# Loading the rounded half of the weights by casting GpSimd transfers in an attention and LoRA-expert layer

### What is the reference?

```python
h = _layernorm(x) * (1 + ca) + sa
x = x + ga * attn(h)      # q, k, v, softmax(q k^T / sqrt(128)) v, all heads, then w_o
h = _layernorm(x) * (1 + cb) + sb
x = x + gb * ffn(h)       # top 2 of 8 experts: silu(x1) * x3 with W1, W3, W2 and low-rank A, B of the expert
```

### Which lines change?

Of 28 chunks, heads 0 and 1 and the eight late feed-forward chunks keep ScalarE's rounding. For the other 14 heads and 4 feed-forward chunks (36 pieces) GpSimd issues a second transfer from HBM that casts float32 to fp32r on the way and writes hi directly; the plain copy is loaded as before, and GpSimd's subtraction waits for both. The transfers of a step's pieces are issued one step ahead, those of steps 0 and 1 together before the loop.

```diff
+def by_act(piece):
+    kind, c = piece
+    return ("ffn", c) in LATE_CHUNKS if kind.startswith("ffn") else c < 2
+
+HI_BY_ACT = {p: n for n, p in enumerate([p for p in PIECES if by_act(p)])}
+HI_BY_DMA = {p: n for n, p in enumerate([p for p in PIECES if not by_act(p)])}
+HI_SEMS = 8
...
@@ ScalarE
             def split_hi(piece):
+                if not by_act(piece):
+                    return
...
@@ GpSimd
+            def load_hi(piece):
+                kind, c = piece
+                if kind == "qk":
+                    at_least(pool, proj_ready, BATCHES_BEFORE[max(c - QK_RING + 1, 0)])
+                    at_least(pool, w_lo_ready, AT["qk", c - QK_RING] + 1 if c >= QK_RING else 0)
+                elif kind == "vo":
+                    at_least(pool, o_ready, c - VO_RING + 1)
+                    at_least(pool, w_lo_ready, AT["vo", c - VO_RING] + 1 if c >= VO_RING else 0)
+                _, hi, _ = split_places(piece)
+                cols = {"qk": slice(0, QK), "vo": slice(QK, CHUNK), "ffn left": slice(0, CHUNK // 2), "ffn right": slice(CHUNK // 2, CHUNK)}[kind]
+                n = HI_BY_DMA[piece]
+                if n >= HI_SEMS:
+                    pool.wait_ge(hi_loaded[n % HI_SEMS], 16 * (n // HI_SEMS))
+                nc.gpsimd.dma_start(hi, (ffn if kind.startswith("ffn") else heads)[c, :, cols]).then_inc(hi_loaded[n % HI_SEMS], 16)
+
             def split_lo(piece):
-                pool.wait_ge(w_hi_ready, AT[piece] + 1)
+                if by_act(piece):
+                    pool.wait_ge(w_hi_ready, HI_BY_ACT[piece] + 1)
+                else:
+                    slot, filled = slot_of(piece)
+                    pool.wait_ge(raw_loaded[slot], 16 * (filled + 1))
+                    pool.wait_ge(hi_loaded[HI_BY_DMA[piece] % HI_SEMS], 16 * (HI_BY_DMA[piece] // HI_SEMS + 1))
...
             for piece in PIECES[:4]:
                 split_lo(piece)
+            for piece in PIECES_OF_STEP[0]:
+                load_hi(piece)
             for i in range(NSTEPS):
+                for piece in PIECES_OF_STEP[i + 1] if i + 1 < NSTEPS else []:
+                    if not by_act(piece):
+                        load_hi(piece)
                 if i >= POOL_VALUES + 2:
                     split_values_lo(i - 2)
```

More of the change, by code:

```diff
@@ L296, in layer_kernel @@
         w_hi_ready, w_lo_ready = sem("w_hi_ready"), sem("w_lo_ready")
+        hi_loaded = [sem(f"hi_loaded{n}") for n in range(HI_SEMS)]
         silu_ready_c, mod_ready = sem("silu_c_ready"), sem("mod_ready")
```

### What does the profiler show before the change?

The page is one execution under the profiler, slowest core; times in us unless marked ns, Lnnn a source line. Parts: engine busy times, 40 slices in busy tenths (PEclk is TensorE's granted clock), DMA queues, the critical chain, the costliest instruction groups (busy, mean ns, idle before and its releaser), DMA issues. The chain is left out here.

```text
span 269.1 us, 5326 instructions; the slowest of 8 cores (267.4 to 269.1 us)
## 1 busy us (share of the span) xinstructions
PE 249.1 (93%) x1930; PEld 239.6 (89%) x1930; DVE 191.9 (71%) x399; ACT 145.1 (54%) x387; POOL 143.6 (53%) x152
## 2 busy tenths in 40 slices
PE   6689988899997999999999999896999999999994
PEld 5689977788985999999999999895999999999994
DVE  3165899999999878888897786749466675333365
ACT  2149648766695476776848578372534524322331
POOL 3215575787788364542534525796648753333320
PEclk9689999999997999999999999998999999999999
DMA  6978222407245000022020000204200001000001
GB/s 158 302 243 281 111 82 79 156 1 236 78 128 185 2 4 0 0 80 80 1 78 2 1 2 0 80 7 150 80 0 2 0 4 39 2 0 0 4 1 39
DMA packets 5642, 18.17 MB, mean 68 GB/s; under 512 B 880, under 2 KB 1392, under 8 KB 5488
## 3 DMA queue, kind: packets, MB, share of 16 engines
q1 hardware_dynamic: 5472, 17.84, 20.3%
q10 hardware_dynamic: 144, 0.00, 0.0%
HBM read 17.31 MB, written 0.52 MB: 66 GB/s over the span
## 5 line engine op out<-in xcount | busy, mean ns | idle before, releaser
L1368 POOL TENSOR_TENSOR wsum_lo<-wsum,wsum_hi 128x256 fp32r<-128x256 f32 (+1 forms) x24 | 22.1, 921 | 45.1 <-ACT wsum_hi L834 37.6
L817 ACT ACTIVATE probs<-ps_s,negmax 128x256 f32<-128x256 f32 x64 | 29.9, 475 | 5.5 <-DVE negmax L1041 5.5
L1359 POOL TENSOR_TENSOR qk_lo<-raw_chunk,qk_hi 128x512 fp32r<-128x512 f32 x16 | 22.9, 1433 | 13.4 <-ACT qk_hi L795 13.4
L1041 DVE TENSOR_REDUCE negmax<-ps_s 128x2 f32<-128x512 f32 x32 | 21.3, 684 | 8.2 <-PE ps_s L137 8.0
L1391 POOL TENSOR_TENSOR first_weighted<-glu,weightT 128x256 f32<-128x256 f32 x14 | 11.3, 810 | 28.7 <-DVE glu L1173 28.7
L1359 POOL TENSOR_TENSOR vo_lo<-raw_chunk,vo_hi 128x512 fp32r<-128x512 f32 x16 | 21.1, 1316 | 7.7 <-ACT vo_hi L795 7.7
L1055 DVE SCALAR_TENSOR_TENSOR wsum<-probs,rinv,half_sum 128x256 f32<-128x256 f32 x32 | 20.5, 641 | 3.4
L809 ACT CAST values_hi<-values 128x256 fp32r<-128x256 f32 (+1 forms) x24 | 11.3, 472 | 20.6 <-DVE values L1068 20.6
L1359 POOL TENSOR_TENSOR late_lo<-raw_chunk,late_hi 128x512 fp32r<-128x512 f32 x16 | 22.0, 1393 | 0.0
L1178 DVE TENSOR_TENSOR v_lo<-second_weighted,v_hi 128x256 fp32r<-128x256 f32 x14 | 9.4, 672 | 15.8 <-ACT v_hi L878 15.8
L135 PE MATMUL ps_o<-values_hi,vo_hi 128*128 128x256 f32 x64 | 18.8, 293 | 1.5 <-DVE values_lo L1072 1.2
(11 more groups left out here) (284 smaller groups left out, 1030.4 us busy)
## 6 DMA issues: line engine op xcount, KB each, us to landing
raw_chunk<-heads SPq DMA_DIRECT2D x16, 512.0 KB, 5.3
raw_chunk<-ffn SPq DMA_DIRECT2D x12, 512.0 KB, 3.4
mod_rest_sb<-mod_rest SPq DMA_DIRECT2D x1, 1024.0 KB, 12.6
x_sb<-x_tok SPq DMA_DIRECT2D x2, 256.0 KB, 3.2
mod_first_sb<-mod_first SPq DMA_DIRECT2D x1, 512.0 KB, 7.0
x2T<-x_chan SPq DMA_DIRECT2D x1, 512.0 KB, 14.3
yT<-y_out SPq DMA_DIRECT2D x4, 128.0 KB, 1.9
c_chan_sb<-c_chan ACTq DMA_DIRECT2D x1, 2.0 KB, 3.5
```

What stands on the lines that cost most here:

```text
L817: nc.scalar.activation(probs[:, j, t, :], ps_s[j][:, t * S:(t + 1) * S], ACT.Exp, bias=negmax[:, n:n + 1], accum_out=rowsum[:, n:n + 1]).t ...
L1041: nc.vector.tensor_reduce(negmax[:, j * QT:(j + 1) * QT], ps_s[j][:].rearrange("p (q s) -> p q s", q=QT), AX.X, ALU.max, negate=True).then ...
L1359: nc.gpsimd.tensor_tensor(lo, source, hi.bitcast(F32), ALU.subtract).then_inc(w_lo_ready, 1)
L1368: nc.gpsimd.tensor_tensor(wsum_lo[:, columns(i)], flat[:, columns(i)], wsum_hi[:, columns(i)].bitcast(F32), ALU.subtract).then_inc(wsum_lo ...
```

### How fast was the old version?

| | |
|---|---|
| time, median of 3 runs | 270.44 us (270.29 to 270.81) |
| span of the profiled execution, slowest core | 269.1 us |
| TensorE busy | 249.1 us, 93% |
| VectorE busy | 191.9 us, 71% |
| ScalarE busy | 145.1 us, 54% |
| GpSimd busy | 143.6 us, 53% |
| DMA, hardware queue q1 | 17.84 MB, 20.3% of 16 engines' span |

### What was predicted before the run?

The prediction took VectorE to bound the head steps, with GpSimd's added issues delaying the column-sum split TensorE waits for. It summed 270.4 + 5.5 - 0.9 to about 275 us, range 268.5 to 284.0.

### Did it help?

Run time went up by 6.5%.

The kernel got slower: 288.35 us (median of 4 runs, 287.65 to 289.08) against 270.62 us, a ratio of 1.0651 (95% interval 1.0629 to 1.0674), 17.7 us more.

What follows compares the result with a forecast made beforehand.

Steps and rivals of the forecast that it cites:

- VectorE bounds the head steps; ScalarE, which is relieved, has slack.: Two-batch head steps, 30 to 100 us: VectorE busy 19.33 and 19.14 of 20 us, ScalarE 15.03; 1 to 2 us to win.
- A step cannot get shorter than VectorE's work: Head steps: VectorE's work is the floor; about 1.5 us of its 40 is idle, so at most 1 to 2 us gained.
- An issue holds GpSimd for 1.0 to 1.3 us, and only under 0.9 us is there no delay.: Steps 0 to 5, four issues each ahead of GpSimd's subtractions: a step grows 0.5 to 1.6 us, together 3 to 10 us.
- a faster kernel, 268.5 us: Issues of 0.5 us or less, subtractions not waiting for ScalarE, column-sum split 1 to 2 us earlier; chance of faster 0.20.
- The delay reaches TensorE by a late split of the column sums.: Head steps: column sums wait for GpSimd's split; TensorE's 5.4 us before line 497 is its longest wait.
- GpSimd's waits for free places, a smaller wait of the same kind.: GpSimd also queues behind the places that project_out frees; claimed smaller, no size given.
- After the head steps nothing changes.: After 100 us TensorE is full, so no change in time is expected there.

### Why was the prediction wrong?

The main cause of the 17.7 us: once GpSimd issues transfers itself, its following instructions keep VectorE, the engine that sets the length of the head steps, waiting through two to four of them on end instead of one, and the same 121 instructions of VectorE take 81.6 us there instead of 69.8. With 36 tiny transfers whose data nobody uses added to the kernel before, the time alone rose from 271.0 to 279.2 us and a step from 8.54 to 9.89 us; with subtractions as close together but no transfer, the kernel took 268.4 us.

Point by point:

- "VectorE bounds the head steps; ScalarE, which is relieved, has slack." Right: VectorE was busy for 19.2 to 19.3 of 20 us before and after, and the 17.5 us less of ScalarE's busy time bought nothing.
- "A step cannot get shorter than VectorE's work", with that work taken as fixed. This is the step that failed: the forecast had no term for longer work of VectorE, and it measured 11.8 us. The durations of VectorE's instructions contained waits for GpSimd (the weighted sum took 0.48 us undisturbed, 1.31 behind a subtraction), so they depend on what GpSimd does; behind GpSimd's transfers nine such instructions took 1.6 to 5.5 us.
- "An issue holds GpSimd for 1.0 to 1.3 us, and only under 0.9 us is there no delay." Mis-sized: 0.53 to 0.75 us, median 0.56. The bound of 0.9 us came from the longest step, 9.92 us with gaps of 2.74 and 0.82; the four behind it took 8.54 to 8.55 us with gaps of 0.9 and 0.8, so that four issues of 0.56 us overrun them by about 0.5 us. But 0.56 us is also close to the 0.5 us from which the forecast saw a faster kernel, 268.5 us. That did not come about, since the loss took another road.
- "The delay reaches TensorE by a late split of the column sums." Wrong for the first steps: GpSimd stood idle before that split until VectorE was done (1.29 us in one step), and TensorE's wait before the column sums, for which the profile names no releaser, only went from 5.4 to 6.8 us. New were 6.8 us in which TensorE's scores waited for VectorE's remainder of the queries and keys, an instruction that had grown no longer but came later.
- "GpSimd's waits for free places, a smaller wait of the same kind." Named, but without a price: 12.2 us in four waits. Behind each, GpSimd ran its late subtractions on end and one instruction of VectorE took 2.7 to 5.5 us. With these four pieces back on ScalarE the kernel took 283.3 and 283.9 us, some 4.8 us less.
- Not foreseen: the first head loaded in this way is needed at once, and GpSimd stood for 4.46 us until it had landed. With that head left to ScalarE the kernel took 285.4 us, 2.9 us less.
- "After the head steps nothing changes." Right: the same work took 165.1 us before and 165.2 after.

The three parts, the small transfers alone, the waits for places and the late first head, are 8.2 + 4.8 + 2.9 = 15.9 of 17.7 us. They were not measured together, the last two runs also left out four and two transfers, and 1.8 us stays unassigned. That the kernel would get slower was forecast, but its main cause was not in the forecast, so the right direction is in good part luck; 275 us and the range to 284 were too low.

The Trainium skill, page "SBUF — State Buffer", section "SBUF: two separate sides", states that of a VectorE instruction with two SBUF inputs and a GpSimd instruction that reads SBUF, the one that starts first has the port pair they share "for the whole instruction" and the other blocks. The kernel before agrees: a weighted sum behind one subtraction took 1.31 us. With transfers issued by GpSimd the trace differs: VectorE stays out over several instructions, up to 5.5 us, though each ends in between; here the measurement decides.

Why the issue has this effect is not shown. The same section says that a transfer issued from GpSimd has its descriptors written through this port pair; that fits, but no run here looked at it apart from the issue as a whole.

### What carries over to other kernels?

Before moving work off an idle engine, look at whom the engine that takes it over shares something with: the slack of ScalarE was free, while GpSimd's is paid for by VectorE where VectorE is full. Read the durations of the limiting engine as work plus waiting, and ask what makes the waiting longer. Where VectorE sets the pace, price transfers from GpSimd's queue by VectorE, even small ones: 36 of them cost 8.2 us. The plain loads from SyncE's queue, 17.84 MB, were there before too, without such a hold-up; the added transfers were not tried from another queue.

### What was not expected of the hardware?

An issue of GpSimd opens no sure gap for VectorE: between two subtractions, 0.57 us of issuing let a waiting weighted sum through no sooner (3.62 us), though another instruction got through behind one subtraction with an issue after it (0.74 us). One issue in a step, ahead of three subtractions, is enough for the hold-up (3.21 us). The bytes matter little for it: 256 KB each or 8 KB each gave steps of 9.91 and 9.89 us.

A subtraction whose two inputs are the same SBUF range took GpSimd 1.04 us, with two ranges 1.27 to 1.29. And the subtractions' wait for ScalarE had a price before the change: without it, and without transfers, the kernel took 268.4 us (with remainders of other values than the reference's), 1.2% less.
